# Eight graph blocks on one Trainium2 chip: graph 1's middle part moves to other PSUM banks, masks get a count per graph, orders shift

## The chip, the cores and the metric

The kernel runs on the 8 cores of one Trainium2 chip. Each core runs the same program on its own two graphs; the cores don't exchange data. The time is the device time of the slowest core in microseconds (us). A core has a matrix engine (TensorE, PE), VectorE (DVE), ScalarE (ACT), GpSimd (POOL) and a queue engine (SyncE, SP). Each runs its own list of instructions in order, and they wait for each other by counting semaphores. PE writes only into PSUM, which has 8 banks of 128 x 512 fp32; the other engines read results from there.

## What is computed

There are 16 graphs of 512 nodes with 128 features, and an adjacency matrix of 0 and 1 for each. Four layers follow each other, each with a residual and a layer norm (shortened from the reference):

```python
x = layernorm(x + attention_block(x, adj))  # 8 heads, allowed = adj or adj.T or self; then ff of 512, inner norms
x = layernorm(x + gat(x, adj))              # e = leaky_relu(h@a_l + h@a_r.T), where(adj > 0, e, -9e15), softmax, @ h
x = layernorm(x + sum_r (adj == r) @ x @ weight[r] + bias)                       # r = 1..4
x = layernorm(x + conv(elu(conv(x))))       # conv(x) = x@w_root + b + ((adj == 1).T @ x / deg) @ w_rel[1]
```

## The kernel before, in words

A core has graphs 0 and 1, written @0 and @1. The work of a graph is cut into named steps, such as `mid.ff1.2@1`: role, step, number, graph. A number is a tile, a half of the nodes (256 of 512), or a half and a pair. Five lists of such names (PE_PROGRAM, ACT_PROGRAM, DVE_PROGRAM, POOL_PROGRAM, SP_PROGRAM) are written out by hand, one for each engine. They alone set the order; nothing is scheduled later. Each step starts with the waits that it needs, such as `pe.wait_ge(ctx_copied, 4)`. A step that waits holds all steps behind it on that engine.

The roles, in the order of the work of one graph:

- `attn`: S computes scores on PE, and DVE adds the barred entries and takes row maxima (L1132). M turns the maxima into a shift. T computes transposed scores with the shift, and ACT takes exp of them (L931). Some tiles are masked by POOL (`mask`, L1406). V multiplies by the values on PE (L687) into the bank C_bank; C copies it out on ACT (L938).
- `mid`: `turn_ctx` transposes the context on PE (L706), `ctx` divides it by its sums on DVE (L1169, L1171), `turn_back` (L556), a copy `back` on ACT, `wo` (L715), `resid.0`/`resid.1` on DVE (L1181, one for each half), then a normalisation: `stats` (L1143), `moments` (L1148), `rstd` on ACT (L1029, L1032) and `apply` (L1159). `turn_z`, `ff1` (L729) and `ff2` (L738) follow, then two normalisations, `turn_y1`, and the third layer's parts: `gat_right` (L751), `gat_max` on DVE (L1209), `score`, `leaky`, `gat_exp`, `gat_h` (L756), `gat_turn` (L766 on PE, copied on ACT at L975) and `gat_sum` (L781). `resid.6`/`resid.7` (L1200) read `gat_sum`; `resid.6` needs sums 0 and 1, `resid.7` sums 2 and 3.
- `late`: `rel_mask` makes the mask of one relation on DVE (L1255); `agg` and `aggb` multiply by it on PE (L804, first and second half of the nodes); `rel` applies the weights (L812). `is_one` (L1263) and `degree` (L1282, L1284) prepare the last layer; `near1`, `near1b`, `near_w`, `root`, `turn_h1`, `near2`, `near2b` compute it, and `store` writes out.

Graph 1's attention runs beside graph 0's middle part, and graph 1's middle part beside graph 0's late part. At the end graph 1's late part stands alone.

PSUM before: `ring0`, `ring1`, `ring2`, `C_bank`, the pair `A_pair` (banks A0 and A1) and `B0`, `B1`. Scores of `attn` use ring and B in turn. All of `mid`, for both graphs, uses A0 for half 0 and A1 for half 1. So graph 1's `turn_ctx` waits until graph 0 has left A: `pe.wait_ge(gat_pT_in, g * 4)` in `mid` on PE, where `gat_pT_in` counts ACT's copies of `gat_turn`. The masks of a graph have two buffers for graph 0 and four for graph 1 (REL_MASKS); `rel_mask.2@0` and `.3@0` wait for `agg_done`, that is, until `aggb.0@0` or `aggb.1@0` has read the old one. One semaphore `rel_mask` counts the masks of both graphs.

## Time and profile before

| what | value |
|---|---|
| median of 3 runs | 185.27 us (185.27, 185.26, 201.2) |
| the profiled execution | 185.32 us |
| its span on the slowest core (core 5) | 183.5 us; cores 182.4 to 183.5 us |
| PE busy | 161.8 us, 88% of the span |
| DVE busy | 144.1 us, 79% |
| ACT busy | 115.0 us, 63% |
| POOL busy | 74.9 us, 41% |
| mean granted TensorE clock by core | 0.941 to 0.965 |

The span is the time from the first to the last instruction of a core; the device time has another 1.8 us around it. Busy time is the sum of an engine's instructions. The rows further down come from core 5 unless they say another core. Times in them are microseconds from the start of the span. In a row of the timeline the first number is the start, the second the duration of the group; "x8" says how many instructions are put together, and "[0.69 <-POOL probs L1406]" that the engine was idle for 0.69 us before it and what ended that.

### The profile page before, as it was taken

To read this page: it belongs to the slowest core of one execution; us is meant where nothing else is said; L and a number is where in the kernel's file an instruction comes from. 1 tells how busy PE (TensorE), PEld (TensorE's weight loads), DVE (VectorE), ACT (ScalarE), POOL (GpSimd) and SP (SyncE) were. 2 spreads that over 40 slices of the span, in tenths; PEclk is the share of its full clock that TensorE was granted. 3 is DMA by queue.
4 is the path that set the end of the run, shared out by engine and by line. 5 is a ranking of instruction groups with operands and counts; after the bars stand their busy time and mean duration, and the time that the engine had idled before them with its cause. 6 is when DMAs were issued, how large, how long until landed. Compare 5 with 4: busy or idle time off the path is not lost. (4 is left out here: it accounts for less than half of the span.)

```text
span 183.5 us, 3126 instructions; the slowest of 8 cores (182.4 to 183.5 us)
## 1 busy us (share of the span) xinstructions
PE 161.8 (88%) x1004; PEld 99.5 (54%) x1004; DVE 144.1 (79%) x461; ACT 115.0 (63%) x269; POOL 74.9 (41%) x88
## 2 busy tenths in 40 slices
...
GB/s 115 78 175 37 150 80 264 254 0 0 2 5 0 2 0 4 0 0 0 0 5 0 0 2 4 0 0 4 2 0 0 0 4 0 57 0 2 4 0 57
DMA packets 2464, 5.99 MB, mean 33 GB/s; under 512 B 400, under 2 KB 912, under 8 KB 2192
## 3 DMA queue, kind: packets, MB, share of 16 engines
...
## 5 line engine op out<-in xcount | busy, mean ns | idle before, releaser
L1406 POOL TENSOR_TENSOR probs<-probs,allowed 128x512 f32<-128x512 f32 x40 | 47.2, 1214 | 21.6 <-ACT probs L931 21.0
L1132 DVE CUSTOM_DVE_ANT_0 ring<-ring,barred 128x512 f32<-128x512 f32 x42 | 28.7, 713 | 3.6 <-PE ring L639 3.3
L931 ACT ACTIVATE probs<-ring 128x512 f32<-128x512 f32 x37 | 20.7, 600 | 8.1 <-PE ring L672 5.5
L1132 DVE CUSTOM_DVE_ANT_0 B_bank<-B_bank,barred 128x512 f32<-128x512 f32 x22 | 15.2, 711 | 3.3 <-PE ring L639 1.7
L931 ACT ACTIVATE probs<-B_bank 128x512 f32<-128x512 f32 x27 | 15.5, 602 | 3.4 <-PE B_bank L672 1.8
L639 PE MATMUL ring<-k_pack,q_pack 64*128 64x512 f32 x42 | 15.2, 496 | 2.6 <-DVE maxima L1132 1.9
L687 PE MATMUL C_bank<-probs,values 128*32 128x512 f32 x128 | 16.6, 603 | 0.7 <-POOL probs L1406 0.7
L1431 POOL TENSOR_TENSOR skip<-state,rows 128x512 f32<-128x512 f32 x2 | 3.0, 1500 | 32.5 <-DVE state L1159 32.5
L1159 DVE TENSOR_SCALAR state<-state,moments,rstd 128x128 f32<-128x128 f32 x40 | 13.7, 388 | 1.8 <-ACT rstd L1032 1.5
L1029 ACT ACTIVATE log_var<-moments,eps_tile 128x2 f32<-128x2 f32 x24 | 7.0, 292 | 10.0 <-DVE moments L1148 9.9
L662 PE MATMUL ring<-q_pack,k_pack 64*128 64x512 f32 x37 | 12.4, 452 | 0.2 <-DVE maxima L1132 0.2
L1143 DVE BATCH_NORM_STATS2 stats<-state 128x6 f32<-128x128 f32 x48 | 11.3, 280 | 0.4
L1424 POOL TENSOR_TENSOR skip<-state,rows 128x256 f32<-128x256 f32 x4 | 3.8, 949 | 18.5 <-DVE state L1159 18.5
L639 PEld LDWEIGHTS ring<-k_pack,q_pack 64*128 64x128 f32 x42 | 6.2, 193 | 9.4 <-DVE maxima L1132 5.6
L666 PE MATMUL ring<-shift,hot 64*128 64x512 f32 x37 | 10.6, 394 | 0.0
L662 PE MATMUL B_bank<-q_pack,k_pack 64*128 64x512 f32 x27 | 9.8, 468 | 0.5 <-ACT shift L924 0.3
L639 PE MATMUL B_bank<-k_pack,q_pack 64*128 64x512 f32 x22 | 9.7, 530 | 0.2 <-DVE maxima L1132 0.2
L1132 DVE DVE_READ_ACCUMULATOR2_ANT maxima<- 128x1 f32 x64 | 9.0, 140 | 0.0
L666 PE MATMUL B_bank<-shift,hot 64*128 64x512 f32 x27 | 8.3, 390 | 0.0
L662 PEld LDWEIGHTS ring<-q_pack,k_pack 64*128 64x128 f32 x37 | 5.2, 184 | 5.3 <-issue 3.0
L1148 DVE BATCH_NORM_AGGREGATE moments<-stats 128x2 f32<-128x6 f32 x48 | 5.9, 163 | 2.1
L639 PEld LDWEIGHTS B_bank<-k_pack,q_pack 64*128 64x128 f32 x22 | 3.8, 201 | 6.7 <-DVE maxima L1132 3.7
...
## 6 DMA issues: line engine op xcount, KB each, us to landing
...
```

What stands on the lines that cost most here:

```text
L639: nc.tensor.matmul(bank_of(g, "S", i), pair_of(q_packs, g, h)[:, t * P:(t + 1) * P], pair_of(k_packs, g, h), start=True, stop=True, tile_p ...
L662: nc.tensor.matmul(bank, pair_of(k_packs, g, h)[:, kt * P:(kt + 1) * P], pair_of(q_packs, g, h), start=True, stop=False, tile_position=pla ...
L666: last = nc.tensor.matmul(bank, hot[at, half, :], shift[g][grp][at, :], start=False, stop=on_pool, tile_position=place_of(h))
L687: last = nc.tensor.matmul(C_bank[j * SLOT:(j + 1) * SLOT, :], values[g][:, kt, grp * GROUP + j, :], probs[n % 4][:, j, :], start=(kt == 0) ...
L931: nc.scalar.activation(probs[slot % 4][:, j, :], bank_of(g, "T", n), ACT.Exp, scale=SCALE).then_inc(exped, 1)
L1029: nc.scalar.activation(third(log_var[g][:, ts(h)]), moments[g][:, ts(h), 1:2], ACT.Ln, bias=eps_tile[:, :]).then_inc(log_ready[role], 1)
L1132: nc.vector.tensor_tensor_reduce(out=bank, in0=bank, in1=barred[g][:, t, :], scale=1.0, scalar=-3e38, op0=ALU.add, op1=ALU.max, accum_out= ...
L1143: last = nc.vector.bn_stats(stats[g][:, t, :], state[g][:, t, :])
L1148: last = nc.vector.bn_aggr(moments[g][:, t, :], stats[g][:, t, :])
L1159: last = nc.vector.tensor_scalar(rows_t, rows_t, moments[g][:, t, 0:1], rstd[g][:, t:t + 1], ALU.subtract, ALU.mult)
L1406: nc.gpsimd.tensor_tensor(probs[n % 4][:, j, :], probs[n % 4][:, j, :], allowed[:, n % TILES, :], ALU.mult).then_inc(masked, 1)
L1424: nc.gpsimd.tensor_tensor(half, state[g][:, ts(n), :], row("g1", PER_HALF), ALU.mult).then_inc(z_scaled, 1)
```

## The change

The lines of the changed kernel are 3 higher than those before.

1. `ring0` and `ring2` become two halves of one tensor `ring_pair`, and `ring1` becomes `ring_one`. Graph 1's middle part uses `ring_pair` where it used `A_pair`. Its `turn_ctx` drops the wait for `gat_pT_in`; the second pair of its `ff1`, which goes to A, gets it instead. Its `gat_sum` and late part use A1 and A0 where they used `ring2` and `ring0`.
2. `rel_mask` becomes one semaphore for each graph.
3. The orders of PE, ACT, DVE and SP move by a few places each. What the text speaks of: V.1@0 behind T.7@0 on PE; C.1@1 directly behind `gat_turn.1@0` on ACT; `turn_ctx.0@1` behind `gat_sum.1@0`; `ff2.0@1` ahead of `turn_z.1@1`; `rel_mask.1@0`, `is_one.0@0`, `moments.4@0`, `rel_mask.3@0`, `rel_mask.3@1` and `degree.0@1` on DVE; `near1b.0@0` ahead of `gat_h.1@1` on PE; the two loads of x on SP in the other order. In the late part several neighbours among `near`, `near_w`, `turn_h1` and `rel` swap.

```diff
-        OWN = 3
-        ring = [ctx.enter_context(nc.psum_tensor(f"ring{i}", [P, 512], F32))[:, :] for i in range(OWN)]
+        ring_pair = ctx.enter_context(nc.psum_tensor("ring_pair", [P, 2, 512], F32))
+        ring_one = ctx.enter_context(nc.psum_tensor("ring_one", [P, 512], F32))
+        ring = [ring_pair[:, 0, :], ring_one[:, :], ring_pair[:, 1, :]]
...
+        mid_pair = [A_pair, ring_pair]
+        M = [A, [ring[0], ring[2]]]
...
-        gat_bank = [B, [C_bank[:, :], ring[2]]]
-
-        late_bank = [[B[0], B[1], ring[1]], [ring[0], C_bank[:, :], ring[2]]]
+        gat_bank = [B, [C_bank[:, :], A[1]]]
+
+        late_bank = [[B[0], B[1], ring[1]], [A[0], C_bank[:, :], A[1]]]
...
-        rel_mask = sem("rel_mask")
+        rel_mask = [sem(f"rel_mask{g}") for g in range(GRAPHS)]
...
-            return [late_bank[g][0]] + (A if g else []) + [late_bank[g][2]]
+            return [late_bank[g][0]] + (M[g] if g else []) + [late_bank[g][2]]
...
-            return (ring[0], ring[2])[h] if g and pair else A[h]
+            return A[h] if g and pair else M[g][h]
...
                     pe.wait_ge(ctx_copied, g * 2 + 2)
-                    if g:
-                        pe.wait_ge(gat_pT_in, g * 4)
-                    else:
+                    if g == 0:
...
                     elif g == 0:
                         pe.wait_ge(ff1_in[h], 1)
+                    else:
+                        pe.wait_ge(gat_pT_in, 4)
...
-                        pe.wait_ge(rel_mask, g * 4 + (n + 1))
+                        pe.wait_ge(rel_mask[g], n + 1)
...
-                                            ALU.is_equal).then_inc(rel_mask, 1)
+                                            ALU.is_equal).then_inc(rel_mask[g], 1)
```

Every other line of the middle part that named `A[h]`, `A[n]` or `A_pair` now names `M[g][h]`, `M[g][n]` or `mid_pair[g]`.

On PE, around graph 1's `turn_ctx` (L706, now L707), between graph 0's `gat_turn` (L766, now L769) and `gat_sum` (L781, now L784). Before, from the last `gat_turn` pieces to `turn_back` (L556):

```order
L781 MATMUL B_bank<-h_nat,big_a 128x128 x8
L766 MATMUL A_pair<-wts,big_b 128x128 x8
L781 MATMUL B_bank<-h_nat,big_a 128x128 x4
L706 MATMUL A_pair<-wts,ctx_T 128x128 x8
L781 MATMUL B_bank<-h_nat,big_a 128x128 x4
L556 MATMUL A_pair<-wts,state 128x128 x2
```

Now, with `wo` (L716) at its end:

```order
L769 MATMUL A_pair<-wts,big_b 128x128 x8
L784 MATMUL B_bank<-h_nat,big_a 128x128 x8
L707 MATMUL ring_pair<-wts,ctx_T 128x128 x4
L769 MATMUL A_pair<-wts,big_b 128x128 x4
L707 MATMUL ring_pair<-wts,ctx_T 128x128 x4
L769 MATMUL A_pair<-wts,big_b 128x128 x4
L784 MATMUL B_bank<-h_nat,big_a 128x128 x4
L559 MATMUL ring_pair<-wts,state 128x128 x2
L784 MATMUL B_bank<-h_nat,big_a 128x128 x4
L716 MATMUL ring_pair<-wts,turned 128x128 x2
```

The two halves of `turn_ctx@1` moved from behind all of `gat_turn` and three of four `gat_sum` to behind the first two `gat_sum`.

On DVE, around graph 1's `apply.1` (`state1`), with graph 0's masks (`is_rel0`, `is_rel1`) and, at the end, `resid.2@1`. Before:

```order
L1148 BN_AGGR moments1<-stats1 128x2
L1255 TENSOR_SCALAR is_rel0<-codes0 128x2048 [waits agg_done]
L1159 TENSOR_SCALAR state1<-state1,moments1,rstd1 128x128 [waits rstd_ready_mid_1]
L1159 TENSOR_SCALAR state1<-state1,moments1,rstd1 128x128
L1255 TENSOR_SCALAR is_rel1<-codes0 128x2048 [waits agg_done]
L1186 TENSOR_TENSOR state1<-A_pair,skip1 128x256 [waits x1_ready_0,ff2_done_0]
```

Now:

```order
L1151 BN_AGGR moments1<-stats1 128x2
L1258 TENSOR_SCALAR is_rel0<-codes0 128x2048 [waits agg_done]
L1258 TENSOR_SCALAR is_rel1<-codes0 128x2048 [waits agg_done]
L1162 TENSOR_SCALAR state1<-state1,moments1,rstd1 128x128 [waits rstd_ready_mid_1]
L1162 TENSOR_SCALAR state1<-state1,moments1,rstd1 128x128
L1258 TENSOR_SCALAR probs3<-codes1 128x2048
L1189 TENSOR_TENSOR state1<-ring_pair,skip1 128x256 [waits x1_ready_0,ff2_done_0]
```

The mask `rel_mask.3@0` (`is_rel1`) moved from behind the two instructions of `apply.1@1` to ahead of them, and `rel_mask.3@1` (`probs3`) came in behind them.

On PE, from graph 1's second `ff1` (L729, now L732) to its `ff2` (L738, now L741). Before:

```order
L729 MATMUL ring<-turned,wts 128x256 x2
L556 MATMUL A_pair<-wts,state 128x128 x2
L738 MATMUL A_pair<-wts,probs 128x128 x8
L729 MATMUL A_pair<-turned,wts 128x256 x2
L729 MATMUL ring<-turned,wts 128x256 x2
```

Now:

```order
L732 MATMUL A_pair<-turned,wts 128x256 x2
L741 MATMUL ring_pair<-wts,probs 128x128 x4
L559 MATMUL ring_pair<-wts,state 128x128 x2
L741 MATMUL ring_pair<-wts,probs 128x128 x4
L732 MATMUL ring_pair<-turned,wts 128x256 x2
L732 MATMUL A_pair<-turned,wts 128x256 x2
```

`turn_z.1@1` (two transposes of `state`) moved from ahead of `ff2.0@1` to between `ff2.0@1` and `ff2.1@1`.

## Rows read from the trace of the kernel before

**Rows 1.** The page: the span of all cores; busy us of each engine.

```profile
span 183.5 us, 3126 instructions; the slowest of 8 cores (182.4 to 183.5 us)
PE 161.8 (88%) x1004; PEld 99.5 (54%) x1004; DVE 144.1 (79%) x461; ACT 115.0 (63%) x269; POOL 74.9 (41%) x88
```

**Rows 2.** Windows, core 5: length, PE PEld DVE ACT POOL busy (count), clock, DMA.

```profile
93.50:112.30 18.80, 18.76 (x137) 11.38 (x136) 16.78 (x55) 14.37 (x34) 3.99 (x4) 1.00 0.01 2
113.40:130.40 17.00, 16.96 (x112) 13.38 (x112) 12.24 (x47) 12.72 (x39) 5.09 (x5) 1.00 0.00 1
130.40:138.00 7.60, 5.10 (x24) 3.64 (x24) 6.70 (x30) 5.57 (x16) 0.00 (x0) 0.78 0.00 1
163.70:183.50 19.80, 10.29 (x81) 8.38 (x80) 12.30 (x42) 9.16 (x24) 0.00 (x0) 0.93 0.04 14
```

**Rows 3.** Timeline, core 5, PE: start, us, engine, line, tiles [idle before <-releaser].

```profile
39.44 1.07 PE L687 MATMUL C_bank<-probs,values 128*32 128x512 f32 x8 [0.69 <-POOL probs L1406]
90.42 0.95 PE L556 MATMUL A_pair<-wts,state 128*128 128x128 f32 x4 [1.34 <-DVE state L1159]
113.44 0.44 PE L556 MATMUL A_pair<-wts,state 128*128 128x128 f32 x2 [1.11 <-DVE state L1159]
131.35 0.70 PE L751 MATMUL A_pair<-turned,gat_right 128*128 128x256 f32 x2 [0.89 <-ACT turned L958]
133.32 0.69 PE L556 MATMUL B_bank<-wts,state 128*128 128x128 f32 x2 [1.27 <-DVE state L1159]
137.63 1.16 PE L756 MATMUL A_pair<-wts,turned 128*128 128x128 f32 x8 [0.34 <-DVE gat_max L1209]
```

**Rows 4.** Timeline, core 5, 102 to 113 us: PE, ACT and DVE around turn_ctx@1.

```profile
102.89 2.01 PE L781 MATMUL B_bank<-h_nat,big_a 128*128 128x128 f32 x16
107.09 1.06 PE L706 MATMUL A_pair<-wts,ctx_T 128*128 128x128 f32 x8
103.09 0.60 ACT L975 ACTIVATE big_a<-A_pair 128x512 f32<-128x512 f32 x1 [0.38 <-PE A_pair L766]
105.86 0.59 ACT L938 ACTIVATE ctx_T<-C_bank 128x512 f32<-128x512 f32 x1
109.15 0.61 DVE L1200 SCALAR_TENSOR_TENSOR state<-B_bank,gat_inv,state 128x128 f32<-128x128 f32 x2
110.84 0.42 DVE L1181 TENSOR_TENSOR state<-A_pair,skip 128x256 f32<-128x256 f32 x1
112.09 1.29 DVE L1159 TENSOR_SCALAR state<-state,moments,rstd 128x128 f32<-128x128 f32 x4
```

**Rows 5.** Timeline, core 5, 115 to 119 us: PE, DVE and POOL around turn_z.1@1.

```profile
116.16 0.38 PE L804 MATMUL ring<-is_rel,part_lo 128*128 128x512 f16 x1
117.24 0.39 PE L556 MATMUL A_pair<-wts,state 128*128 128x128 f32 x2
117.46 2.03 PE L738 MATMUL A_pair<-wts,probs 128*128 128x128 f32 x16
115.90 1.23 DVE L1159 TENSOR_SCALAR state<-state,moments,rstd 128x128 f32<-128x128 f32 x2 [0.24 <-ACT rstd L1032]
117.05 0.68 DVE L1255 TENSOR_SCALAR is_rel<-codes 128x2048 f16<-128x2048 bf16 x1
115.06 1.73 POOL L1431 TENSOR_TENSOR skip<-state,rows 128x512 f32<-128x512 f32 x1
```

**Rows 6.** Timeline, core 5, 76 to 82 us: DVE's mask and POOL beside it.

```profile
79.19 1.65 DVE L1255 TENSOR_SCALAR is_rel<-codes 128x2048 f16<-128x2048 bf16 x1
76.44 5.40 POOL L1406 TENSOR_TENSOR probs<-probs,allowed 128x512 f32<-128x512 f32 x4
```

**Rows 7.** Timeline: DVE's barred codes on core 5, on core 3; core 3's PE.

```profile
42.39 1.44 DVE L1094 TENSOR_TENSOR barred<-codes 128x2048 bf16<-128x2048 bf16 x1
40.76 2.57 DVE L1094 TENSOR_TENSOR barred<-codes 128x2048 bf16<-128x2048 bf16 x1
46.72 0.50 PE L639 MATMUL ring<-k_pack,q_pack 64*128 64x512 f32 x1 [0.93 <-DVE maxima L1132]
```

More of the change, by code:

```diff
@@ L87 @@
-    mid.turn_y1.0@0 mid.turn_y1.1@0 attn.T.12@1 attn.T.13@1 mid.gat_right.0@0 mid.gat_right.1@0 attn.T.14@1 attn.V.3@1
-    attn.T.15@1 mid.gat_h.1@0 attn.V.4@1 mid.gat_h.0@0 attn.V.5@1 attn.V.6@1 mid.gat_turn.0@0 attn.V.7@1
-    mid.gat_turn.1@0 mid.gat_sum.0@0 mid.gat_sum.1@0 mid.gat_turn.2@0 mid.gat_turn.3@0 mid.gat_sum.2@0
-    mid.turn_ctx.0@1 mid.turn_ctx.1@1 mid.gat_sum.3@0 mid.turn_back.0@1 late.agg.0@0 mid.wo.0@1 mid.turn_back.1@1
-    late.agg.1@0 mid.wo.1@1 mid.turn_z.0@1 late.aggb.0@0 mid.ff1.0@1 late.aggb.1@0 mid.ff1.1@1 mid.turn_z.1@1
@@ new lines @@
+    mid.gat_turn.1@0 mid.gat_sum.0@0 mid.gat_sum.1@0 mid.turn_ctx.0@1 mid.gat_turn.2@0 mid.turn_ctx.1@1
+    mid.gat_turn.3@0 mid.gat_sum.2@0 mid.turn_back.0@1 mid.gat_sum.3@0 mid.wo.0@1 mid.turn_back.1@1 mid.wo.1@1
+    late.agg.0@0 late.agg.1@0 mid.turn_z.0@1 late.aggb.0@0 mid.ff1.0@1 late.aggb.1@0 mid.ff1.1@1 mid.ff2.0@1
+    mid.turn_z.1@1 mid.ff2.1@1 mid.ff1.2@1 mid.ff1.3@1 late.agg.2@0 mid.ff2.2@1 mid.ff2.3@1 late.agg.3@0 late.rel.0@0
+    late.aggb.2@0 late.aggb.3@0 late.rel.1@0 late.rel.2@0 late.rel.3@0 mid.turn_y1.0@1 mid.turn_y1.1@1
@@ L162 @@
[L162 to L166 removed]
+    next.bmax.0@0 next.blt.0@0 next.bdiag.0@0 attn.S.0@0 attn.S.1@0 attn.S.2@0 next.bmax.1@0 next.blt.1@0 attn.S.3@0
@@ new lines @@
+    attn.S.31@1 mid.resid.2@0 mid.stats.2@0 late.is_one.0@0 mid.moments.2@0 mid.resid.3@0 mid.stats.3@0
+    mid.moments.3@0 mid.apply.2@0 mid.resid.4@0 mid.apply.3@0 mid.resid.5@0 mid.stats.4@0 mid.moments.4@0
+    mid.stats.5@0 mid.moments.5@0 mid.apply.4@0 mid.apply.5@0 mid.el.0@0 mid.gat_max.0@0 mid.gat_max.1@0
+    mid.gat_max.2@0 mid.gat_max.3@0 mid.el.1@0 mid.leaky.0@0 mid.gat_top.0@0 attn.no_edge.0@1 mid.leaky.1@0
+    mid.leaky.2@0 mid.gat_top.1@0 late.is_one.0@1 late.rel_mask.0@1 mid.gat_inv.0@0 late.rel_mask.1@1
```

166 lines of the change are left out of this document (80 added, 86 removed).

## The prediction

> **What bounds the kernel now.** I read the page first. TensorE (PE) is busy 161.8 of 183.5 us, far ahead of the other engines [rows 1]. A share of 88% says little about a change that touches a few stages, so the windows of core 5, the slowest, come next [rows 2]. In two long stretches PE has no slack at all: 18.76 us of work in 18.8 us (93.5 to 112.3), 16.96 in 17.0 (113.4 to 130.4). From 130.4 to 138 lies a hole, 5.10 us of work in 7.6, at a mean granted clock of 0.78, which lies between the two levels, 1.2 and 2.4 GHz. After 163.7 the picture turns: PE works 10.29 of 19.8 us and waits in a chain of latencies that ends with the stores. The timeline of PE then gives each wait outside the tail a name and a size [rows 3]: 0.69 us at 39.44 before V.1 of graph 0 (mask on POOL), 1.34 at 90.42 before the turn of y1 of graph 0, 1.11 at 113.44 before turn_z.0 of graph 1 (normalisation on VectorE, DVE), and 0.89, 1.27 and 0.34 in the hole at 130.4.
>
> The change neither adds nor removes matrix work, and the tail keeps its form. So the time can move only by these six waits, 5.64 us together, by new ones, and by the clock at 130.4. With all six gone it would be 185.32 - 5.64 = 179.7 us: the frame for all that follows.
>
> The sum stands against the profiled execution: 185.32 us, of which 183.5 are the span and 1.8 lie around it. The median of the three runs is 185.27 us, the same to 0.05 us.
>
> **The change part by part.**
>
> (a) *Graph 1's middle part in ring banks 0 and 2.* Before, turn_ctx.0@1 writes bank A0, so it waits until ScalarE (ACT) has copied all four gat_turn results of graph 0 out of the A banks; its input, the copy C.1@1, stands behind the gat_turn.2 copy on ACT, at 105.86 [rows 4]. Now that wait is gone. C.1@1 comes directly behind the gat_turn.1 copy, which ends at 103.09 + 0.60 = 103.7, and turn_ctx.0@1 stands behind gat_sum.0 and .1 of graph 0 on PE. Those start at 102.89 and take 2.01 us, so turn_ctx.0@1 starts near 105.0 instead of 107.09, 2.1 us earlier. I do not take 2.1 us as the gain. The chain goes on over resid.0@1 on DVE, at 110.84, and in DVE's order that still stands behind resid.7@0, at 109.15, which needs gat_sum.3@0 of graph 0. The same PE work lies ahead of gat_sum.3 as before, so resid.7@0 stays near 109.15 and ends near 109.75: resid.0@1 can start 1.1 us earlier than before. From there to turn_z.0@1 the normalisations of both graphs share DVE (1.29 us for four apply instructions [rows 4]). Of the 1.1 us I expect two thirds to reach PE: turn_z.0@1 at 112.7 instead of 113.44, a gain of **0.7 us**. The upper end is the whole wait, 1.11. The lower end is 0: in the new order gat_sum.0 follows close on the copy that it needs, and gat_turn, gat_sum and turn_ctx alternate, so PE can get waits between 103 and 110 that it did not have, up to the copy's 0.60 us for one.
>
> (b) *rel_mask.3@0 ahead of apply.1@1.* On DVE the mask now stands before the two apply.1@1 instructions, for which turn_z.1@1 on PE waits, and the mask itself waits for aggb.1@0. That ends at 116.16 + 0.38 = 116.54 [rows 5], with the 0.7 of (a) near 115.85. At 0.68 us, as it ran at 117.05, the mask ends near 116.55; apply.1@1, which took 1.23 us at 115.90, ends near 117.8, or near 117.2 at half of that, which is the pace of 1.29 us for four. When does PE want it? Turn_z.1@1 started at 117.24; 0.7 earlier is 116.54, but ff2.0@1 now stands ahead of it, half of the 2.03 us at 117.46. So PE arrives near 117.5. That cover about meets the mask: I take **0**. The gain can't be above 0, since PE has no wait there now. The other end: a mask at 1.65 us, as at 79.19 [rows 6], and a slow apply end at 115.85 + 1.65 + 1.23 = 118.7, a wait of 1.2 us; with the cover gone as well (ff2.0@1 waiting for its own input) 2.2.
>
> The price hangs on why a mask takes 0.68 us or 1.65. At 79.19 POOL masked probabilities, 5.40 us without a break from 76.44 [rows 6]; at 117.05 POOL had just ended a 1.73 us addition that began at 115.06 [rows 5]. With (a) that addition starts near 114.4 and ends near 116.1, so it overlaps the mask's first quarter of a microsecond only, and I take the fast value. The Trainium skill states for such a pair (SBUF — State Buffer, "Who interferes with whom") that DVE and GpSimd share a pair of ports, that an instruction like this mask can hold it whole, and that the one that comes second fully blocks. By that rule the mask would wait out the rest of the addition, some 0.25 us, and the sum would be 0.2 us worse; the rows at 79.19 agree that the cost is large, with a full stream of POOL work beside it.
>
> (c) *V.1@0 behind S.15, T.6 and T.7.* PE waited 0.69 us for POOL at 39.44 [rows 3]. Now ready work fills that, and the shift M.1@0 comes earlier. But DVE's next block, the barred codes of graph 1, meets POOL's masks: its first instruction takes 1.44 us on core 5 and 2.57 on core 3, and there PE then waits 0.93 us for the maxima [rows 7]. Into which of the two core 5 falls is a matter of tenths. I take a gain of **0.2**, near the lower end because the scores of graph 1 wait for that block whatever PE does before; bounds +0.69 and -0.93.
>
> (d) *The hole at 88.* On DVE rel_mask.1@0 moves ahead of four score steps, is_one.0@0, as wide as the mask, from ahead of resid.2@0 to between its stats.2 and moments.2, and moments.4 goes ahead of stats.5. The mask took 1.65 us beside POOL's work [rows 6]. DVE does the same work up to the normalisation on which PE waits 1.34 us, in another order. I take **0**; bounds +0.6 (one of the two falls outside POOL's 5.40 us and takes about 0.7 instead of 1.65, less what the score steps then wait) and -0.9 (is_one, now inside the chain, meets more POOL work).
>
> (e) *The hole at 130.4.* The degree pair of graph 1, two instructions of four columns, goes behind late.apply.0@0, for which PE waited 1.27 us [rows 3]; near1b.0@0 is put ahead of gat_h.1@1, where PE waited 0.34. I take **0.3**, about the second of these, since gat_max on DVE gates gat_h either way and the pair is short. Bounds 0 and twice the 0.34, 0.68. The clock is not counted: 5.10 us of work at 0.78 would be 4.0 at full clock [rows 2], so at most 1.1 us lies there.
>
> (f) The rest costs nothing. One count per graph makes agg.2@0 and agg.3@0 wait for their own masks, the later of which ends near 116.6 by (b), while both stand behind ff1.3@1, which comes after the ff2 work that begins at 117.46. rel_mask.3@1 goes from DVE's queue at 106.45 to behind apply.1@1, where DVE next waits for that ff2 work. New banks in the late part and two loads on SP in other order have no wait on them in the trace; in the tail PE is half idle, so moves among its matmuls have room.
>
> Sum: 0.7 + 0 + 0.2 + 0 + 0.3 = 1.2 us; 185.3 - 1.2 = **184.1 us**.
>
> **The rivals.** *The whole advance arrives.* If the normalisations do not collide, (a) gives 1.11, (c) 0.69, (e) 0.68, and half of the 1.1 us at the low clock goes too: 3.0 together, 182.3 us. For it: turn_ctx is 2.1 us early, and each hole is really there. Against: resid.7@0 stands in between. Chance 0.18, half of it beyond 2%, because (d) can add 0.6 and the rest of the clock 0.5.
>
> *The mask blocks DVE, and it becomes slower.* rel_mask.3@0, waiting for aggb.1@0 in front of apply.1@1, holds PE at turn_z.1@1 once apply.1@1 ends later than 117.5; from 118.7 on the loss eats the whole 1.2 us, and at the far end, 2.2, the time is 184.1 + 2.2 = 186.3 us. For it: the wait is new and real, and a mask did take 1.65. Against: ff2.0@1 as cover and POOL's addition moving away. Chance 0.14.
>
> *The advance is absorbed.* The cores lie within 182.4 to 183.5 [rows 1], so another core can become the last one, and small waits between 103 and 110 can take what is won at 112.3: 185.2 us, chance 0.16. That the change does not do what it says would need turn_ctx.0@1 still to start near 107; its remaining inputs are C.1@1 and the order on PE. Chance 0.02, also 185.2 us.
>
> **How the numbers follow.** The forecast has 0.50, from 183.5 to 184.8 us. The range goes from 182.0 (whole advance) to 186.0 (mask, all but its far end). 2%, about what a measurement of this kernel tells from no change, is 181.6 and 189.0 us. Faster: half of the first rival and a little more, 0.11. Slower by 2% needs several bad ends at once, 0.03. Within: 0.86.
>
> **What would show it.** Right: turn_ctx.0@1 near 105 and resid.0@1 near 109.8; the wait before turn_z.0@1 near 0.4 instead of 1.11; none above 0.3 before turn_z.1@1; the 0.69 at 39 gone, with the first barred instruction telling whether it was kept; the hole at 130.4 shorter by 0.3. Wrong: more than 1 us of wait before turn_z.1@1, more than 0.7 of new PE waits between 103 and 110, or a hole at 88 that changed by more than 0.5 either way.

## The result: slower by 2%, where a small gain was forecast

| | before | changed |
|---|---|---|
| median | 185.69 us (4 runs; beside the experiments 185.9 to 186.2, 19 to 31 runs each) | 189.19 us (187.97, 188.60, 189.79, 190.44) |
| ratio | | 1.020, interval 1.010 to 1.030 |
| cores' spans, profiled execution | 182.4 to 183.5 us | 181.5 to 188.7 us |

The forecast was 184.1 us, the range 182.0 to 186.0. The time lies above it. The interval excludes that nothing changed; whether the loss is above or below 2% it leaves open. Ratios leave out runs in which a die as a whole, or the run as a whole, lies above the others; where runs spread widely, the median of all stands beside the ratio. The profiled execution of the changed kernel took 190.44 us. The page's head and its first part:

```profile
span 188.7 us, 3124 instructions; the slowest of 8 cores (181.5 to 188.7 us)
PE 163.9 (87%) x1004; PEld 100.2 (53%) x1004; DVE 144.5 (77%) x461; ACT 114.8 (61%) x269; POOL 73.5 (39%) x88
```

PE's busy time rose by 2.1 us against [rows 1] with the same matmuls. The next view has span and mean granted TensorE clock of each core:

```profile
core 0: 182.8 us, clock 0.952
core 1: 187.1 us, clock 0.948
...
core 5: 188.7 us, clock 0.939
core 6: 181.5 us, clock 0.964
```

This is the reading that the whole case turns on. Core 6 is faster than every core of before; cores 1 and 5, on different dies, are 4.2 and 5.8 us behind the median of the rest, 182.9. In the other three runs it is other sets of cores that lie at 186 to 188 us (0 and 7; 0, 4, 5 and 7; 0, 1, 2 and 3). So a core loses in some executions only, and the time is that of the slowest of eight. The question is where a losing core loses, so I cut the span of single cores at instructions that every kernel has (S.31@0 is DVE's last score step of graph 0, S.0@1 its first of graph 1; the numbers are differences of start times):

| stretch, us | before, core 5 | before, core 3 | changed, core 6 | changed, core 5 |
|---|---|---|---|---|
| S.0@0 to S.31@0 | 28.88 | 27.68 | 27.83 | 28.61 |
| S.31@0 to S.0@1 | 4.54 | 5.79 | 5.96 | **8.17** |
| S.0@1 to turn_y1@0 | 44.14 | 44.13 | 44.30 | **45.87** |
| turn_y1@0 to turn_z.0@1 | 23.02 | 23.03 | **22.28** | **22.28** |
| turn_z.0@1 to gat_right@1 | 17.91 | 17.92 | 17.92 | 17.92 |
| gat_right@1 to the end | 52.17 | 52.19 | 51.59 | 52.30 |

The first stretch varies by up to 2 us from core to core in every kernel, and the last takes 51.6 us, or 52.2 and more where the granted clock was low near 133. The stretch from turn_y1@0 to turn_z.0@1 is sharp to 0.05 us, but for cores 0 and 1 of before, which took 24.58: there the granted clock was at the lower of its two levels, 1.2 GHz, for 3.4 us from 89.7 and 90.1 on, just behind the PE wait of 1.3 us ahead of turn_y1@0. Two stretches moved: at the place of step (a) all eight cores now take 22.3, 0.74 less than the six undisturbed ones before; and around DVE's barred block of graph 1, the place of step (c), there is a loss: 8.17 us on cores 1 and 5, 5.91 to 5.96 on the other six, 4.54 (five cores) or 5.79 before.

**The block on a core that does not lose.** Timelines of the changed kernel, core 6, DVE and then POOL (start, duration, engine, line, operation, tiles). The two rows at L1135 are S.31@0 and S.0@1. A POOL row that shows no wait is the end of a longer stream.

```profile
39.45 0.73 DVE L1135 CUSTOM_DVE_ANT_0 ring_one<-ring_one,barred 128x512 f32<-128x512 f32 x1
...
40.09 1.90 DVE L1097 TENSOR_TENSOR barred<-codes 128x2048 bf16<-128x2048 bf16 x1
42.02 1.53 DVE L1101 TENSOR_SCALAR barred<-barred 128x2048 bf16<-128x2048 bf16 x1
43.59 1.60 DVE L1107 TENSOR_TENSOR barred<-barred,not_self 128x128 bf16<-128x128 bf16 x4
45.41 0.70 DVE L1135 CUSTOM_DVE_ANT_0 ring_pair<-ring_pair,barred 128x512 f32<-128x512 f32 x1 [0.22 <-DVE barred L1107]
```

```profile
39.74 3.26 POOL L1409 TENSOR_TENSOR probs<-probs,allowed 128x512 f32<-128x512 f32 x2
43.89 4.56 POOL L1409 TENSOR_TENSOR probs<-probs,allowed 128x512 f32<-128x512 f32 x4 [0.89 <-ACT probs L934]
```

A free block takes 1.22 + 0.69 + 0.63 and the gaps between them, 2.6 us (shown by an experiment below), and a free mask on POOL about 1.15. Here two masks take 3.26, one of them 2.1: DVE's first instruction waited out the running mask (1.90 instead of 1.22), the next mask then waited for DVE, and L1101 for that mask (1.53 instead of 0.69). At 43.89 come the four masks of mask.4@0, and one of the four diagonal multiplications loses a whole mask: 1.60 instead of 0.63. Together 5.10 us.

**The block on a core that loses**, the same two views of core 5:

```profile
42.11 0.73 DVE L1135 CUSTOM_DVE_ANT_0 ring_one<-ring_one,barred 128x512 f32<-128x512 f32 x1
...
42.76 2.99 DVE L1097 TENSOR_TENSOR barred<-codes 128x2048 bf16<-128x2048 bf16 x1
45.78 0.69 DVE L1101 TENSOR_SCALAR barred<-barred 128x2048 bf16<-128x2048 bf16 x1
46.51 3.56 DVE L1107 TENSOR_TENSOR barred<-barred,not_self 128x128 bf16<-128x128 bf16 x4
50.28 0.70 DVE L1135 CUSTOM_DVE_ANT_0 ring_pair<-ring_pair,barred 128x512 f32<-128x512 f32 x1 [0.22 <-DVE barred L1107]
```

```profile
41.28 3.38 POOL L1409 TENSOR_TENSOR probs<-probs,allowed 128x512 f32<-128x512 f32 x3
46.57 4.52 POOL L1409 TENSOR_TENSOR probs<-probs,allowed 128x512 f32<-128x512 f32 x4 [1.91 <-ACT probs L934]
```

The block begins at the same distance ahead of mask.4@0 as on core 6 (3.81 us, there 3.80). But where the running mask ended, POOL's next one went first: three masks in 3.38 us without a break, and DVE waited through two of them (2.99). So the diagonal multiplications begin when mask.4@0 begins, and three of the four lose a mask each: 3.56 = 0.63 + 3 × 0.98. The block takes 7.31 us.

The Trainium skill (SBUF — State Buffer, "Who interferes with whom") states that a VectorE instruction with two inputs in SBUF contends with GpSimd's reads; the 1.90 and 2.99 of L1097 beside masks, and the 1.22 without, agree. It also states, of the two-port modes, that whoever issues first holds the pair and the other fully blocks; the pair of blocks above shows that who goes first at the end of a mask is not fixed by which engine waited.

**What PE makes of it.** PE's wait for the first maxima of graph 1 in the timelines of core 6 and core 5:

```profile
46.22 0.49 PE L642 MATMUL ring_pair<-k_pack,q_pack 64*128 64x512 f32 x1 [1.05 <-DVE maxima L1135]
...
51.09 0.50 PE L642 MATMUL ring_pair<-k_pack,q_pack 64*128 64x512 f32 x1 [3.24 <-DVE maxima L1135]
```

And the windows behind these waits, core 6 and core 5 (length; busy PE, PEld, DVE, ACT, POOL with counts; granted clock; DMA):

```profile
46.20:52.00 5.80, 5.51 (x34) 2.79 (x34) 5.35 (x17) 3.82 (x9) 5.19 (x6) 1.00 0.02 6
...
52.50:56.40 3.90, 3.90 (x20) 1.40 (x21) 2.23 (x8) 2.12 (x5) 2.27 (x2) 0.56 0.03 8
```

Core 5 waits 3.24 us instead of 1.05, and then the granted clock falls close to the lower of its two levels, 1.2 GHz, for 3.9 us, while PE has work without a break. At full clock that work takes some 0.56 × 3.9 = 2.2 us: by this estimate 1.7 are lost. With 3.24 − 1.05 = 2.2 of waiting this makes 3.9, against 3.78 in the two stretches of the table (54.04 − 50.26). Core 1, whose block was the same, ran four microseconds from 50 on at 0.50 and lost 4.8. The length of the wait alone does not decide: ahead of turn_y1@0 before, waits of 1.3 us had a low clock behind them on cores 0 and 1 and none on the other six.

### The profile page after: what moved, and what is told of

It is laid out like the page before. It is cut to its first block, busy times and chain, and to the rows that moved or that the text cites. A ratio compares the mean times of both kernels' runs of the same rounds, so it can differ in the third digit from the quotient of the medians.

```text
span 188.7 us, 3124 instructions; the slowest of 8 cores (181.5 to 188.7 us)
## 1 busy us (share of the span) xinstructions
PE 163.9 (87%) x1004; PEld 100.2 (53%) x1004; DVE 144.5 (77%) x461; ACT 114.8 (61%) x269; POOL 73.5 (39%) x88
## 4 chain that ended last, share of the span: by engine, by line
PE 61%; DVE 20%; ACT 8%; issue 6%; DMA 3%; DVEq 0%; ACTq 0%
PE C_bank L690 6%; DMA x_turned<-xT 3%; PE ring_pair L642 3%; PE A_pair L565 2%; DVE state L1162 2%; DVE stats L1146 2%; PE B_bank L784 2%; PE B_bank L642 2%; PE A_pair L741 2%; PE ring_pair L741 2%; PE B_bank L665 2%; PE B_bank L815 2%; PE C_bank L815 2%; DVE barred L1107 2%; PE A_pair L732 2%
## 5 line engine op out<-in xcount | busy, mean ns | idle before, releaser
L1409 POOL TENSOR_TENSOR probs<-probs,allowed 128x512 f32<-128x512 f32 x40 | 45.3, 1163 | 27.9 <-ACT probs L934 26.2
L1135 DVE CUSTOM_DVE_ANT_0 ring_pair<-ring_pair,barred 128x512 f32<-128x512 f32 x28 | 19.9, 715 | 3.9 <-PE ring_one L642 3.5
L642 PE MATMUL ring_pair<-k_pack,q_pack 64*128 64x512 f32 x28 | 14.3, 515 | 4.1 <-DVE maxima L1135 3.2
L934 ACT ACTIVATE probs<-ring_pair 128x512 f32<-128x512 f32 x25 | 15.0, 598 | 4.1 <-PE ring_pair L675 2.2
L1135 DVE CUSTOM_DVE_ANT_0 B_bank<-B_bank,barred 128x512 f32<-128x512 f32 x20 | 13.9, 709 | 4.2 <-PE B_bank L642 2.5
L1135 DVE CUSTOM_DVE_ANT_0 ring_one<-ring_one,barred 128x512 f32<-128x512 f32 x16 | 11.5, 720 | 1.1 <-PE ring_pair L642 1.1
L665 PE MATMUL ring_pair<-q_pack,k_pack 64*128 64x512 f32 x25 | 11.7, 469 | 0.7 <-DVE maxima L1135 0.4
L642 PEld LDWEIGHTS ring_pair<-k_pack,q_pack 64*128 64x128 f32 x28 | 5.6, 202 | 10.3 <-DVE maxima L1135 6.2
L669 PE MATMUL ring_pair<-shift,hot 64*128 64x512 f32 x25 | 9.9, 397 | 0.0
L1135 DVE DVE_READ_ACCUMULATOR2_ANT maxima<- 128x1 f32 x64 | 9.0, 141 | 0.0
L642 PE MATMUL ring_one<-k_pack,q_pack 64*128 64x512 f32 x16 | 7.9, 493 | 0.3 <-DVE maxima L1135 0.3
```

The source lines that it names most:

```text
L642: nc.tensor.matmul(bank_of(g, "S", i), pair_of(q_packs, g, h)[:, t * P:(t + 1) * P], pair_of(k_packs, g, h), start=True, stop=True, tile_p ...
L665: nc.tensor.matmul(bank, pair_of(k_packs, g, h)[:, kt * P:(kt + 1) * P], pair_of(q_packs, g, h), start=True, stop=False, tile_position=pla ...
L669: last = nc.tensor.matmul(bank, hot[at, half, :], shift[g][grp][at, :], start=False, stop=on_pool, tile_position=place_of(h))
L934: nc.scalar.activation(probs[slot % 4][:, j, :], bank_of(g, "T", n), ACT.Exp, scale=SCALE).then_inc(exped, 1)
L1135: nc.vector.tensor_tensor_reduce(out=bank, in0=bank, in1=barred[g][:, t, :], scale=1.0, scalar=-3e38, op0=ALU.add, op1=ALU.max, accum_out= ...
L1409: nc.gpsimd.tensor_tensor(probs[n % 4][:, j, :], probs[n % 4][:, j, :], allowed[:, n % TILES, :], ALU.mult).then_inc(masked, 1)
```

## The experiments

Two theories came first. Theory A: V.1@0 behind T.7@0 lets PE arrive earlier, which shifts DVE's barred block of graph 1 into POOL's masks, and the four diagonal multiplications lose one mask each. The rival, B: the loss comes from elsewhere (the ScalarE order, banks, a clock that falls by itself), and the block is only where it is seen. In the table, "mask.4" is the median time from the block's start to the first mask of mask.4@0; all values of a block are from the profiled executions, by core.

| kernel | mask.4 | block, us (cores) | median, us | ratio to before |
|---|---|---|---|---|
| before | 3.64 | 3.68 (5), 4.93 (3) | 185.9 to 186.2 | |
| changed | 3.80 | 5.1 (6), 7.31 (2) | 189.19 | 1.020 [1.010, 1.030] |
| changed_again | 3.80 | 5.09 (7), 7.33 (1) | 188.95 | 1.015 [1.001, 1.028], one run |
| v1_back | 3.21 | 2.74 (8) | 184.35 | 0.993 [0.990, 0.996] |
| v1_alone | 4.75 | 4.3 (6), 4.54, 4.85 | 184.89 | 0.994 [0.991, 0.998] |
| one_diag | 3.80 | 3.92 (4), 4.2 (4) | 184.46 | 0.993 [0.990, 0.997] |
| no_mask_2 | 3.98 | 2.62 (8) | 185.05 | 0.994 [0.990, 0.998] |
| before_early | 4.76 | 4.53, 4.85 (7) | 184.18 | 0.991 [0.987, 0.995] |
| before_early_one_diag | 4.76 | 4.08 (5), 4.33 (2), 4.64 | 184.75 | 0.993 [0.990, 0.995] |
| pe_early_alone | 4.02 | 4.12 (7), 5.36 | 189.11 (185.64 to 191.13) | 1.000 [0.994, 1.006], three lowest runs |
| act_back | 4.02 | 4.11 (4), 5.37 (2), 6.37 (2) | 188.77 | 1.019 [1.013, 1.026] |
| act_alone | 4.48 | 3.69 (4), 3.96 (4) | 185.74 | 0.999 [0.995, 1.004] |
| v1_back_one_diag | 3.21 | 2.54 (8) | 185.09 | 0.997 [0.994, 1.000] |

**v1_back**: the changed kernel, with V.1@0 where it was on PE.

```diff
-attn.S.14@0 attn.T.6@0 attn.S.15@0 attn.T.7@0 attn.V.1@0 attn.M.1@0
+attn.S.14@0 attn.V.1@0 attn.T.6@0 attn.S.15@0 attn.T.7@0 attn.M.1@0
```

> The changed kernel with V.1@0 alone put back on PE, to directly behind S.14@0. Port theory: the time is lost because PE no longer stands 0.69 us ahead of V.1@0, so the scores before graph 1's barred codes end earlier against POOL's stream of masks, and DVE's barred instructions meet one mask more on every core, three more on some. Then from the last score of graph 0 to the first of graph 1 it takes 4.5 or 5.8 us again on every core, none at 8.2, and the time is about 184.0 us (the 1.3 us that the later stages won stay). Rival theory, the new order on ACT (spread.3@1, M.1@0 and the exponentials around them) is what shifts the masks: the 8.2 us stay on some cores and the time stays at 188 to 190 us.

Measured: 184.35 us, ratio 0.993, and no core loses (181.1 to 183.0). Core 5, DVE and POOL:

```profile
43.57 1.34 DVE L1097 TENSOR_TENSOR barred<-codes 128x2048 bf16<-128x2048 bf16 x1
44.95 0.69 DVE L1101 TENSOR_SCALAR barred<-barred 128x2048 bf16<-128x2048 bf16 x1
45.68 0.63 DVE L1107 TENSOR_TENSOR barred<-barred,not_self 128x128 bf16<-128x128 bf16 x4
```

```profile
42.68 1.15 POOL L1409 TENSOR_TENSOR probs<-probs,allowed 128x512 f32<-128x512 f32 x1
46.78 5.70 POOL L1409 TENSOR_TENSOR probs<-probs,allowed 128x512 f32<-128x512 f32 x5 [2.95 <-ACT probs L934]
```

The block starts at 43.57, 0.26 us before the last mask of the earlier group ends, and is over before 46.78: it fits the gap. One step of PE's order decides between a gain of 0.7% and a loss of 2%.

**v1_alone**: the kernel before, with V.1@0 moved and nothing else.

```diff
-attn.S.14@0 attn.V.1@0 attn.S.15@0 attn.T.6@0 attn.T.7@0 attn.M.1@0
+attn.S.14@0 attn.S.15@0 attn.T.6@0 attn.T.7@0 attn.V.1@0 attn.M.1@0
```

> The kernel before with V.1@0 alone moved on PE to behind T.7@0. Port theory: from the last score of graph 0 to the first of graph 1 it takes 5.9 us on most cores and about 8.2 on some, and the time rises to 187.5 to 191 us. Rival theory (ACT's order): the time stays within 1 us of the kernel before, or falls by 0.3 because the wait of 0.69 us is gone.

A miss: 184.89 us, faster than before. Core 1, DVE and POOL:

```profile
40.31 3.45 DVE L1094 TENSOR_TENSOR barred<-codes 128x2048 bf16<-128x2048 bf16 x1
...
44.52 0.63 DVE L1104 TENSOR_TENSOR barred<-barred,not_self 128x128 bf16<-128x128 bf16 x4
```

```profile
39.29 3.38 POOL L1406 TENSOR_TENSOR probs<-probs,allowed 128x512 f32<-128x512 f32 x3
45.05 5.70 POOL L1406 TENSOR_TENSOR probs<-probs,allowed 128x512 f32<-128x512 f32 x5 [2.38 <-ACT probs L931]
```

DVE's first instruction waits through two masks, but mask.4@0 begins 4.75 us after the block's start, not 3.80, and the diagonal multiplications are free (on the six cores with 4.3 us DVE's first instruction is the free one, and one multiplication takes 1.06 beside the last mask of the earlier group). So V.1's move alone is not the loss; it costs in the block and gains more ahead of it. From S.0@0 to turn_y1@0 the median core takes 76.58 us, before 77.58.

**one_diag** and **no_mask_2**: the changed kernel, once with the four diagonal multiplications as one instruction, once without POOL's masks of slot 2 of graph 0. In the second PE bars that slot instead, by four more matmuls (1008 for 1004), which the kernel adds for every slot that is not in MASKED; POOL_PROGRAM loses mask.2@0.

```diff
-                    for t in range(TILES):
-                        d = barred[g][:, t, t * P:(t + 1) * P]
-                        last = nc.vector.tensor_tensor(d, d, not_self[:, :], ALU.mult)
-                    last.then_inc(allow, 1)
+                    d = barred[g].rearrange("p t (k c) -> p (t k) c", c=P)[:, 0::TILES + 1, :]
+                    nc.vector.tensor_tensor(d, d, third2(not_self[:, :]).broadcast_to((P, TILES, P)), ALU.mult).then_inc(allow, 1)
```

```diff
-MASKED = ((0, 1, 2, 4, 5, 6), (0, 2, 4, 6))
+MASKED = ((0, 1, 4, 5, 6), (0, 2, 4, 6))
```

> The changed kernel with the four diagonal multiplications of graph 1's barred codes done by one DVE instruction over the same 4 x 128 columns. Port theory: each of the four can lose against one POOL mask (0.22 becomes 1.19 us); one instruction can lose only once, so the worst case falls from 7.3 us for the barred block to about 5.1, no core has the 8.2 us, and the time is 184 to 185.5 us. Rival theory: the order on ACT or the banks make the loss, and the time stays at 188 to 190 us.

> The changed kernel with the tile slot 2 of graph 0 barred by PE (four more matmuls of 512 columns, about 0.9 us of PE) instead of masked by POOL. Port theory: POOL's stream then ends before graph 1's barred codes start on DVE; the block takes about 1.1 + 0.7 + 0.6 = 2.4 us on every core, unblocked, the cores lie close together, and the time is 182.5 to 184.5 us. Rival theory (ACT's order or banks): the loss stays and PE's 0.9 us come on top, 189 to 191 us.

Measured: 184.46 and 185.05 us. DVE in one_diag, core 2, and in no_mask_2, core 5:

```profile
40.71 2.99 DVE L1097 TENSOR_TENSOR barred<-codes 128x2048 bf16<-128x2048 bf16 x1
43.73 0.69 DVE L1101 TENSOR_SCALAR barred<-barred 128x2048 bf16<-128x2048 bf16 x1
44.46 0.43 DVE L1106 TENSOR_TENSOR barred<-barred,not_self 128x512 bf16<-128x512 bf16 x1
```

```profile
41.99 1.23 DVE L1097 TENSOR_TENSOR barred<-codes 128x2048 bf16<-128x2048 bf16 x1
...
43.98 0.63 DVE L1107 TENSOR_TENSOR barred<-barred,not_self 128x128 bf16<-128x128 bf16 x4
```

On core 2 of one_diag POOL went first, just as on a losing core of the changed kernel (2.99). But only one instruction is left to lose a mask, and no core loses: blocks 3.9 or 4.2 us, spans 180.7 to 181.8. Without POOL's masks of slot 2 the block is free: 2.62 us on all eight. Both take away the collision and keep V.1's new place, and in both the loss of 2% is gone. Since one_diag changes nothing but the four multiplications, theory B is out for the changed kernel.

**before_early** and **before_early_one_diag**: the changed kernel with v1_alone's order of PE here (T.6@0 again behind S.15@0, V.1@0 behind T.7@0, and, left out of the cut, spread.3@1 again ahead of T.5@0); the second also with the one diagonal instruction.

```diff
-attn.S.14@0 attn.T.6@0 attn.S.15@0 attn.T.7@0 attn.V.1@0
+attn.S.14@0 attn.S.15@0 attn.T.6@0 attn.T.7@0 attn.V.1@0
```

> The changed kernel with PE's order between T.4@0 and M.1@0 as in the kernel before, except V.1@0, which stays behind T.7@0. Port theory, in the form that the meeting of DVE's barred block with POOL's stream decides and not V.1@0 as such: the last score of graph 0 comes earlier, against POOL's stream by about 0.65 us more than in the changed kernel, the block takes 4.3 us on most cores, and the masks of slot 4 come only after it. Time 183.0 to 184.0 us: the 184.9 of the kernel before with V.1@0 moved, less the 1.3 us of the later stages. Rival theory (V.1@0 behind T.7@0 is itself the loss): some cores keep a block of over 6 us and the time is above 187.

> As the last one, and the four diagonal multiplications in one DVE instruction. Port theory: there is one instruction less that can lose against a mask at each of four places, so the block is 4.0 to 4.9 us, and the time 182.8 to 183.8 us. Rival theory: as for the last one, above 187.

Measured: 184.18 and 184.75 us. The blocks of before_early were mostly 4.85 us, not the 4.3 I expected, yet it is the fastest median of all, 0.9% under before. The one instruction shortens the block by 0.2 us where both met the earlier masks in the same way (4.85 to 4.64, 4.53 to 4.33); the five cores with 4.08 are another outcome at the masks, as on six cores of v1_alone, with DVE's first instruction free (1.22). It gains nothing measurable in the time: from S.31@0 to turn_y1@0 it takes 49.7 to 49.8 us, where before_early took 50.0 on seven cores and 49.7 on one.

**pe_early_alone**, **act_alone**, **act_back**: what shifts mask.4@0? The first is the kernel before with the changed order of PE around V.1@0 (T.6@0 ahead of S.15@0 and spread.3@1 behind T.5@0 too), the second the kernel before with the changed order of ACT up to T.16@0, the third the changed kernel with ACT's old one.

```diff
 ACT, act_alone (act_back the other way round)
-attn.T.11@0 next.spread.3@1 attn.T.12@0 attn.T.13@0 attn.T.14@0 attn.M.1@0 attn.T.15@0 attn.T.16@0 next.proj.2@1
+attn.T.11@0 attn.T.12@0 attn.T.13@0 next.spread.3@1 attn.T.14@0 attn.T.15@0 attn.M.1@0 next.proj.2@1 attn.T.16@0
```

> The kernel before with PE's order between T.4@0 and M.1@0 of the changed kernel, all else as before (ACT's order too). Port theory: where the barred block meets POOL's stream is set by PE's order alone, so the block takes 5.1 us on most cores and 7.3 on some, and the time is 188.5 to 191.5 us (the changed kernel without the 1.3 us of its later stages). Rival theory: it needs ACT's new order as well (the masks of slot 4 then come later): no block above 4.9 us, and the time is 185 to 186.5 us.

> The kernel before with ACT's order up to T.16@0 of the changed kernel; PE's order as before. If ACT's order brings the masks of slot 4 forward by 0.2 us: they begin at about 3.4 instead of 3.64 us after the block's start, where the last two diagonal multiplications run (3.32 and 3.46), so these lose a mask each time: the block takes 4.6 us and more instead of 3.7 on all cores, up to 6, and the time is 186.5 to 188.5 us. If ACT's order has no part: 3.7 or 4.9 us as before, and 185.5 to 186.3 us.

> The changed kernel with ACT's order up to T.16@0 as in the kernel before; PE's new order stays. If ACT's order brings the masks of slot 4 forward: they begin at 4.03 us after the barred block's start instead of 3.80, the fourth diagonal multiplication slips in ahead of them, the block takes 4.1 us on cores that win the first meeting and 5.35 on those that lose it (5.1 and 7.3 in the changed kernel), and the median falls by 1 to 3 us, to 186 to 188 us. If PE's order alone makes the loss: 5.1 and 7.3 stay, and 189.

act_alone: 185.74 us, no change; mask.4@0 came later (4.48), where I expected it earlier (3.4). act_back: 188.77, so the loss stays without ACT's new order, more than the 186 to 188 expected. It also shows the size between: on core 7 two multiplications lost a mask (block 6.37), and PE's wait (timeline) and the window around it read

```profile
49.11 0.49 PE L642 MATMUL ring_pair<-k_pack,q_pack 64*128 64x512 f32 x1 [2.00 <-DVE maxima L1135]
```

```profile
48.00:52.00 4.00, 2.89 (x11) 2.33 (x13) 3.22 (x11) 0.45 (x2) 2.22 (x2) 0.69 0.00 0
```

Behind a wait of 2.00 us the clock fell here, behind one of 1.05 on core 6 above it did not. pe_early_alone ran between 185.64 and 191.13 us; its profile caught the lowest, with blocks of 4.12 (expected 5.1) and 5.36. In eight of the other ten runs one to three single cores lie at 186 to 189 us, as in the changed kernel. Whether PE's moves alone bring the loss, without ACT, banks or later orders, is therefore not shown: the three runs that its ratio counts say no change, the median of all speaks for it, and no trace of a run with such a core was taken.

**changed_again**: the changed kernel once more, for the spread.

> The changed kernel once more, for the share of cores that lose. Port theory: the block takes 5.1 or 7.3 us and nothing between; a core loses about one time in four, so a run in which none of eight does has a chance of about one in ten: most times lie between 187 and 190.5 us, one or two near 184.5 to 185.5. Rival theory (a steady loss on certain cores of one chip): the same cores lose in every run, or none on this chip.

188.95 us (186.95 to 189.82); in the profiled execution core 1 alone had the long block (7.33) and alone set the time, with 188.0 us against 181.8 to 182.9.

**v1_back_one_diag**: v1_back with the one diagonal instruction.

> The changed kernel with V.1@0 behind S.14@0 and one instruction for the diagonal. In that order the block meets no mask (2.74 us on every core), so all that is left to win is the shorter work of one instruction (0.43 us at most instead of 0.63): block 2.55 us, time 184.0 to 184.4 us, no change that three rounds can tell from 184.35.

The block fell from 2.74 to 2.54 us, S.0@1 to S.31@1 grew by 0.17, and the time was 185.09, not under v1_back. From S.31@0 to turn_y1@0 nothing changed (48.1 us), so those 0.2 us were not what held PE there. That its median is 0.7 above v1_back's stays open; the stretch ahead of the block, which the edit does not touch, was 0.6 longer in its profile.

**The gain of 0.74 us.** All of these are v1_back, with one more thing undone, so that the loss does not cover it.

```diff
 old_advance: PE, ACT and DVE orders of before from gat_right@0 to turn_z.0@1, and rel_mask.3@1 on DVE; the new banks stay. On PE:
-mid.gat_sum.1@0 mid.turn_ctx.0@1 mid.gat_turn.2@0 mid.turn_ctx.1@1
+mid.gat_sum.1@0 mid.gat_turn.2@0 mid.gat_turn.3@0 mid.gat_sum.2@0 mid.turn_ctx.0@1 mid.turn_ctx.1@1
 ungrouped: PE's order of before up to gat_turn.1@0; turn_ctx.0@1 stays early
-attn.V.3@1 attn.T.14@1 attn.T.15@1 mid.gat_h.0@0 mid.gat_h.1@0 attn.V.4@1 attn.V.5@1 attn.V.6@1 attn.V.7@1 mid.gat_turn.0@0
+attn.T.14@1 attn.V.3@1 attn.T.15@1 mid.gat_h.1@0 attn.V.4@1 mid.gat_h.0@0 attn.V.5@1 attn.V.6@1 mid.gat_turn.0@0 attn.V.7@1
 mask_3_back: DVE
-late.rel_mask.2@0 late.rel_mask.3@0 mid.apply.1@1
+late.rel_mask.2@0 mid.apply.1@1 late.rel_mask.3@0
 old_is_one: DVE, rel_mask.1@0 and is_one.0@0 (and moments.4@0) where they were
-attn.no_edge.0@0 late.rel_mask.1@0 attn.S.28@1
+attn.no_edge.0@0 attn.S.28@1
```

> The changed kernel with V.1@0 behind S.14@0 (184.35 us), and the orders of PE, ACT and DVE between graph 0's gat_right and graph 1's turn_z.0 as in the kernel before; the new banks stay. Theory: the gain of about 0.75 us from the turn of y1 of graph 0 to turn_z.0@1 comes from turn_ctx.0@1 and C.1@1 being early; then that stretch takes 23.0 us again instead of 22.3, the wait before turn_z.0@1 is 1.1 again, and the time is about 185.1 us. Rival theory: the banks alone free it, or other moves do: the stretch stays at 22.3 and the time at 184.4.

> The changed kernel with V.1@0 behind S.14@0 (184.35 us), and PE's order from T.14@1 to gat_turn.1@0 as in the kernel before (V.3 to V.7 of graph 1 mixed with the halves of gat_h and with gat_turn.0); turn_ctx stays early. Theory: the grouping of like steps on PE gave 0.6 of the 0.75 us that the stretch from the turn of y1 of graph 0 to turn_z.0@1 won, so it takes 22.8 to 22.9 us instead of 22.3 and the time is about 184.9 us. Rival theory: turn_ctx.0@1 and C.1@1 gave it; then the stretch stays within 0.15 us of 22.3 and the time at 184.4.

> The changed kernel with V.1@0 behind S.14@0 (184.35 us), and rel_mask.3@0 back behind apply.1@1 on DVE. Theory: the mask's new place costs nothing, since ff2.0@1 covers it; the stretch from turn_z.0@1 to graph 1's first gat_right stays at 17.9 us and the time at 184.2 to 184.6 us. Rival theory, the new wait costs PE something before turn_z.1@1: the stretch gets 0.3 to 1.2 us shorter and so does the time.

> The changed kernel with V.1@0 behind S.14@0 (184.35 us), and DVE's rel_mask.1@0, is_one.0@0 and moments.4@0 in the places of the kernel before. Theory: these three moves shorten the stretch from the last score to the first gat_max of graph 0 by 0.45 us (16.8 to 16.35), so that comes back: 16.8 us and a time of about 184.8 us. Rival theory: the 0.45 us come from PE's order in that stretch (V.2@1 behind T.10@1): 16.35 us and 184.4 us stay.

| kernel | turn_y1@0 to turn_z.0@1 | median, us | ratio |
|---|---|---|---|
| v1_back | 22.28 | 184.35 | 0.993 |
| old_advance | 23.03 | 185.97 | 1.001 [0.999, 1.003] |
| ungrouped | 22.59 | 184.95 | 0.995 [0.991, 0.999] |
| mask_3_back | 22.28 | 184.73 | 0.994 [0.991, 0.997] |
| old_is_one | 22.28 | 184.90 | 0.993 [0.990, 0.996] |

Timelines of PE in the changed kernel, core 6, and in old_advance, core 0 (turn_y1@0, the first turn_ctx@1, turn_z.0@1):

```profile
89.71 0.95 PE L559 MATMUL A_pair<-wts,state 128*128 128x128 f32 x4 [1.21 <-DVE state L1162]
...
104.07 0.60 PE L707 MATMUL ring_pair<-wts,ctx_T 128*128 128x128 f32 x4
...
111.99 0.44 PE L559 MATMUL ring_pair<-wts,state 128*128 128x128 f32 x2 [0.28 <-DVE state L1162]
```

```profile
90.88 0.95 PE L560 MATMUL A_pair<-wts,state 128*128 128x128 f32 x4 [1.20 <-DVE state L1163]
...
107.49 1.04 PE L708 MATMUL ring_pair<-wts,ctx_T 128*128 128x128 f32 x8
...
113.91 0.44 PE L560 MATMUL ring_pair<-wts,state 128*128 128x128 f32 x2 [1.11 <-DVE state L1163]
```

With old orders in new banks the 1.11 us is back and the gain gone: the banks alone give nothing, they only permit the order. (The median of old_advance is 1.6 us above v1_back's; this stretch holds 0.75 of it, and the rest stays open.) ungrouped splits it, between the two theories: 0.31 us come from PE's order up to gat_turn.1@0, in which like steps stand together, the other 0.43 from all else that old_advance puts back, the early turn_ctx and the orders of ACT and DVE beside it. mask_3_back changes no stretch. In old_is_one S.0@1 to S.31@1 falls from 31.62 to 31.01 us and S.31@1 to turn_y1@0 rises from 12.92 to 13.50: the 0.45 us that I expected was not there, the work only changed sides.

## Why the prediction was wrong, step by step

- **(a) graph 1's middle part early: +0.7; measured 0.74, against the six undisturbed cores of before.** From turn_y1@0, turn_ctx.0@1 starts after 14.36 us (forecast 105.0 − 90.42 = 14.6; before 16.67), turn_z.0@1 after 22.28 (forecast 112.7 − 90.42 = 22.28), with a wait of 0.28 for the forecast 0.4. Resid.0@1 started after 19.06 (forecast 19.4). But the account behind the size is half right, and that the size came out is in part luck. New PE waits between 103 and 110, which I put into the lower bound, did come, 0.25 and 0.47 us, together just over the 0.7 that the prediction names as a sign of being wrong, so the waits fell by only 0.11. The rest was cheaper PE work, V, gat_h and gat_turn side by side with their like: between old_advance and v1_back their starts advance 0.27, 0.20 and 0.15 us faster, while the `gat_sum` steps became slower. That I had not seen at all.
- **(b) rel_mask.3@0: 0; measured 0.** In the changed kernel turn_z.1@1 follows ff2.0@1 without a wait, though the mask took 0.76 us and not 0.68 (on core 6 POOL's addition, 113.61 + 1.72, ended 0.20 us after the mask's start at 115.13, so a wait for all of the rest, 0.25 us in the prediction, did not show); mask_3_back moved nothing.
- **(c) V.1@0: +0.2, bounds +0.69 and −0.93; this step failed.** I priced the block by its first instruction, with the worst case of [rows 7]: 2.57 us and a PE wait of 0.93. Three things were missing. First, behind it stand four short multiplications, and each that meets mask.4@0 loses a whole mask, 0.98 us; on core 3 before, one of them already did (below, with 1.60 for 0.63). The block has a far end of 7.31 us, not 4.93. Second, a longer PE wait costs more than itself where the clock falls after it: 2.2 us of wait came with 1.7 at 0.56. Third, I saw that core 5 could fall into either case "by tenths", and then priced one core. With eight, the time is the bad case as soon as one core is in it. Measured from S.0@0 to turn_y1@0: 78.82 us on the median core against 77.58, so −1.24 in this execution (−0.54 in changed_again), and 82.5 to 83.9 on the losing ones, −5 to −6. The move itself was worth +1.0 (v1_alone) where the later masks stay out of the way. The row of before, core 3, that stands behind the 2.57 of [rows 7]:

```profile
44.09 1.60 DVE L1104 TENSOR_TENSOR barred<-barred,not_self 128x128 bf16<-128x128 bf16 x4
```

- **(d) the DVE orders at 88: 0; measured 0** (old_is_one), with the bounds of +0.6 and −0.9 unneeded.
- **(e) the hole at 130.4: +0.3; measured 0.** The rows of the changed kernel, core 6:

```profile
129.91 0.70 PE L754 MATMUL ring_pair<-turned,gat_right 128*128 128x256 f32 x2 [0.90 <-ACT turned L961]
131.90 0.44 PE L559 MATMUL B_bank<-wts,state 128*128 128x128 f32 x2 [1.29 <-DVE state L1162]
...
135.58 1.16 PE L759 MATMUL ring_pair<-wts,turned 128*128 128x128 f32 x8 [0.18 <-DVE gat_max L1212]
136.98 0.28 PE L836 MATMUL ring_one<-codes,part_hi 128*128 128x256 bf16 x1 [0.24 <-DVE part_lo L1281]
```

  And before, on core 0, which like core 6 ran this hole at full clock:

```profile
136.36 1.16 PE L756 MATMUL A_pair<-wts,turned 128*128 128x128 f32 x8 [0.70 <-DVE gat_max L1209]
```

  The 0.89 and 1.27 of [rows 3] are unchanged. The 0.34 was read on core 5, where the granted clock was low; at full clock the wait ahead of gat_h was 0.70, and it became 0.18, so near1b.0@0 did fill it. But near1.1@0, now sooner behind gat_h, brought 0.24 of its own (the row at 136.98), and the steps ahead take more time: gat_turn.0@1 starts 7.93 us after gat_right@1 on core 0 before and 7.95 now. From gat_right@1 to the end cores 0 and 2 take 51.6 us in both kernels.
- **(f)** the rest: no wait of the kind it names appears in the trace.

**The rivals.** The slower rival had the right sign at the wrong place: rel_mask.3@0 never held PE. The whole advance did not come, since (c) and (e) brought nothing; "absorbed" is refuted at 112 by the 0.74. The true course stood in the text as the lower bound of (c) and as "a matter of tenths", and became no rival. Without (c), so in v1_back, the time is 184.35 us against the forecast of 184.1. That is luck in part: (a) came, the 0.3 of (e) did not, and 0.57 us that no step forecast were won from S.31@0 to turn_y1@0 (48.13 for 48.70), where the block meets hardly a mask (2.74 us).

**What remains.** Shown: the collision, its sizes and its removal in three ways (v1_back, one_diag, no_mask_2). Inferred: that the same happened in the unprofiled runs. Open: what lets POOL or DVE go first at the end of a mask, and which move brings mask.4@0 closer. It begins 4.75 us behind the block's start in v1_alone, 4.02 in pe_early_alone and 3.80 in the changed kernel; the first two differ in T.6@0 ahead of S.15@0 and in spread.3@1 behind T.5@0, and neither was moved by itself. Lowest is before_early, 0.9% under before; v1_back, one_diag and before_early_one_diag are 0.7% under it, and their intervals overlap.
